# State-space stage of a four-stage block rewritten: x convolution inside the projection, decay triangles by a scan

### What does this kernel compute?

```python
zxbcdt = jnp.einsum('bld,ed->ble', x, W_in)          # z 256, x 256, B 128, C 128, dt 4
dt = jax.nn.softplus(zxbcdt[..., D_INNER + CONV_CH:] + dt_bias)
conv = lax.conv_general_dilated(xBC.transpose(0, 2, 1), conv_w[:, None, :], window_strides=(1,),
                                padding=[(D_CONV - 1, 0)], ..., feature_group_count=CONV_CH)   # 4 taps
xBC = jax.nn.silu(conv + conv_b[None, :, None]).transpose(0, 2, 1)
decay = jnp.exp(dt * A)                              # A = -exp(A_log), one per head, 4 heads
def step(h, inp):
    a_t, dt_t, x_t, B_t, C_t = inp
    h = h * a_t[:, :, None, None] + (dt_t[:, :, None] * x_t)[..., None] * B_t[:, None, None, :]
    y = jnp.einsum('bhpn,bn->bhp', h, C_t)
    return (h, y)
y = ys + D[None, None, :, None] * xs
y = y * jax.nn.silu(z)
y = y * lax.rsqrt(jnp.mean(y * y, axis=-1, keepdims=True) + EPS) * norm_w
return jnp.einsum('ble,de->bld', y, W_out)
```

### Which lines change?

- x is no longer convolved by VectorE. For each tile TensorE multiplies four shifted windows of the normed rows by weights scaled by each tap (`wth`, `wtl`, made once at the start), adds the bias by one matmul, and so leaves the convolved x with rows on partitions. z goes to the same bank. Only B and C keep the old way, their taps now read PSUM, and the first columns of a second half take a saved `tail`.
- The decay triangle is a `tensor_tensor_scan` on VectorE over exp(dt·A) of each row, sent to all partitions by a store to DRAM and a broadcast load, once per batch. GpSimd's `Uh`/`Ul`, two matmuls, the exponential and the masking of B·C are gone.
- softplus is done once per batch on 32 columns, not per half batch on 16; the normed rows are prepared two batches ahead, by ScalarE and GpSimd.
- D·x is made by GpSimd, the part from the state is added to it by four VectorE instructions, and one identity matmul starts the PSUM sum with it (eight matmul instructions with `Ddiag` before). The gate z multiplies straight from PSUM. The state matmuls of a batch's first and last tile that have nothing to do are left out.
- In the order of TensorE the inside-the-chunk matmuls of a tile and its state matmul are now followed by the turn of the same tile (before: of the tile before). The experts' semaphores are shared by both expert stages.

```diff
+            for b in range(B):
+                par = b % 2
+                sp_.wait_ge(s["m_dc"], b + 1)
+                reached(sp_, s["m_db%d" % par], 16 * (b // 2))
+                sp_.dma_start(d_dram[par], dT[:]).then_inc(s["m_dw"], 16)
+                sp_.wait_ge(s["m_dw"], 16 * (b + 1))
+                reached(sp_, s["m_L"], (b - 1) * T)
+                sp_.dma_start(dB[:, par].rearrange("p c t -> p (c t)"), d_dram[par].unsqueeze(0).broadcast_to([P, T * H * P])
+                              ).then_inc(s["m_db%d" % par], 16)
...
-            def steps_of_a(b, hf, c):
-                q = b * 2 + hf
-                pool.wait_ge(s["m_al"], q + 1)
-                reached(pool, s["m_L"], q * HT + c - 1)
-                up = upto.unsqueeze(1).broadcast_to([P, H, P])
-                pool.tensor_tensor(Uh[:, c % 2], up, fp(ahr[:, hf, c, :]).unsqueeze(2).broadcast_to([P, H, P]),
-                                   ALU.mult).then_inc(s["m_U"], 1)
-                pool.tensor_tensor(Ul[:, c % 2], up, fp(alr[:, hf, c, :]).unsqueeze(2).broadcast_to([P, H, P]),
-                                   ALU.mult).then_inc(s["m_U"], 1)
...
+            def scaled_rows(b, t, par):
+
+                n = b * T + t
+                x4 = xb[:, t % 2, 0:DI].rearrange("p (h e) -> p h e", h=H)
+                pool.wait_ge(s["m_xs"], n + 1)
+                reached(pool, s["m_ie"], n - 1)
+                if t == 0:
+                    pool.wait_ge(s["m_dec"], b + 1)
+                pool.tensor_tensor(xdt[:, t % 2], x4, dtv[:, par, t, :].unsqueeze(2).broadcast_to([P, H, HD]),
+                                   ALU.mult).then_inc(s["m_xdt"], 1)
+                pool.tensor_tensor(xD[:, t % 2].rearrange("p (h e) -> p h e", h=H), x4,
+                                   bc[:, R_D:R_D + H].unsqueeze(2).broadcast_to([P, H, HD]), ALU.mult).then_inc(s["m_xD"], 1)
+                if t < T - 1:
+                    pool.wait_ge(s["m_xdt"], n + 1)
+                    reached(pool, s["m_st"], b * (T - 1) + t - 1)
+                    pool.tensor_tensor(xw[:, t % 2], xdt[:, t % 2], dec[:, par, 1, t, :].unsqueeze(2).broadcast_to([P, H, HD]),
+                                       ALU.mult).then_inc(s["m_xw"], 1)
...
+            def rows_norm(b, hf):
+                q = b * 2 + hf
+                act.wait_ge(s["m_nm"], q + 1)
+                reached(act, s["m_tr"], q - 1)
+                for t in range(hf * HT, (hf + 1) * HT):
+                    act.activation(xn[:, t, :], X[:, b * T + t, :], ACT.Identity, bias=nmean[:, t:t + 1],
+                                   scale=rstd[:, t:t + 1]).then_inc(s["m_xn"], 1)
...
+            def decay_rows(b):
+                act.wait_ge(s["m_dq"], b + 1)
+                reached(act, s["m_dw"], 16 * b)
+                act.activation(dT[:, 1:P], PS[0:T * H, 1, 2 * P + 1:3 * P], ACT.Copy).then_inc(s["m_dc"], 1)
...
+            def gates(b, t):
+                n = b * T + t
+                act.wait_ge(s["m_xz"], n + 1)
+                reached(act, s["m_xdt"], n - 1)
+                reached(act, s["m_xD"], n - 1)
+                act.activation(xb[:, t % 2, 0:DI], PS[:, 2, 0:DI], ACT.Silu).then_inc(s["m_xs"], 1)
+                reached(act, s["m_y4"], n - 1)
+                act.activation(zs[:, t % 2, :], PS[:, 2, DI:2 * DI], ACT.Silu).then_inc(s["m_zs"], 1)
...
+            def rows_in(b, t, par):
+
+                n = b * T + t
+                reached(pe, s["m_zs"], n)
+                if t % HT == 0:
+                    pe.wait_ge(s["m_kl"], b * 2 + t // HT + 1)
+                    pe.wait_ge(s["m_kh"], b * 2 + t // HT + 1)
+                pe.matmul(PS[:, 2, 0:DI], ones_r[0:LOW + 1, :], cbx[:], start=True, stop=False)
+                for w in range(TAPS):
+                    c = slice(PADW - PAD + w + t * P, PADW - PAD + w + (t + 1) * P)
+                    mm3(pe, PS[:, 2, 0:DI], kx[:, 0, par, c], kx[:, 1, par, c], wth[:, w, :], wtl[:, w, :],
+                        start=False, stop=(w == PAD))
+                c = slice(PADW + t * P, PADW + (t + 1) * P)
+                mm3(pe, PS[:, 2, DI:2 * DI], kx[:, 0, par, c], kx[:, 1, par, c], wzh[:], wzl[:]).then_inc(s["m_xz"], 1)
...
+            def intra(b, t):
+
+                n = b * T + t
+                if t > 0:
+                    pe.wait_ge(s["m_y1"], b * (T - 1) + t)
+                else:
+                    pe.wait_ge(s["m_xD"], n + 1)
+                reached(pe, s["m_y4"], n)
+                pe.matmul(PS[:, 5, 0:DI], ident, xD[:, t % 2, :], start=True, stop=False)
+                pe.wait_ge(s["m_mt"], n + 1)
+                pe.wait_ge(s["m_xdt"], n + 1)
+                for h in range(H):
+                    m = pe.matmul(PS[:, 5, h * HD:(h + 1) * HD], MT[:, h, :], xdt[:, t % 2, h, :], start=False, stop=(h == H - 1))
+                m.then_inc(s["m_ie"], 1)
+
+            def state(b, t):
+                n = b * T + t
+                pe.wait_ge(s["m_xw"], b * (T - 1) + t + 1)
+                pe.wait_ge(s["m_xb"], n + 1)
+                reached(pe, s["m_h"], b * (T - 1) + t)
+                pe.matmul(PS[:, 6, DI:2 * DI], xb[:, t % 2, DI:DI + P], xw[:, t % 2].rearrange("p h e -> p (h e)"),
+                          start=True, stop=True).then_inc(s["m_st"], 1)
...
-            def front(b, hf, c):
-
-                q = b * 2 + hf
-                n = q * HT + c
-
-                pe.wait_ge(s["m_U"], n * 2 + 2)
-                reached(pe, s["m_lx"], n)
-                pe.matmul(PS[:, 2, :], after_r[:], Uh[:, c % 2], start=True, stop=False)
-                pe.matmul(PS[:, 2, :], after_r[:], Ul[:, c % 2], start=False, stop=True).then_inc(s["m_L"], 1)
-                if c == 0:
...
+                    if more and c == 0:
+                        project(nb, nh, 0, par if hf == 0 else 1 - par)
+                    if more and c == 2:
+                        project(nb, nh, 1, par if hf == 0 else 1 - par)
+                    if not (last and t == T - 1):
+                        rows_in(*follow(b, t, par))
+                    intra(b, t)
+                    if t < T - 1:
+                        state(b, t)
+                    if not last:
+                        if t == 0:
+                            rows_t2(b + 1, 1)
+                        if t == 4:
+                            decay_t(b + 1)
+                    if not (last and t == T - 1):
+                        front(*follow(b, t, par)[:2])
+                    turn(n, t)
...
-            def rows_lo_half(b, hf):
-                q = b * 2 + hf
-                h = slice(hf * HS, (hf + 1) * HS)
-                dve.wait_ge(s["m_xf"], q + 1)
-                dve.wait_ge(s["m_kh"], q + 1)
-                dve.tensor_tensor(kl[:, h], xTf[:, h], fp(kh[:, h]), ALU.subtract).then_inc(s["m_kl"], 1)
...
+            def tap(b, hf, k, w):
+
+                at_n = taps_before(b, hf, k) + w * (1 + hf)
                 if w == 0:
-                    dve.wait_ge(s["m_pj"], j + 1)
-                    dve.wait_ge(s["m_t3"], j + 1)
-                reached(dve, s["m_cn"], j * 3 + w)
-                dve.scalar_tensor_tensor(cv[:, hf, c, :], pj[:, c, hf * HS + w:hf * HS + w + HS], cw[:, c, w:w + 1],
-                                         cv[:, hf, c, :], ALU.mult, ALU.add).then_inc(s["m_cn"], 1)
+                    dve.wait_ge(s["m_t3"], b * 6 + (2 * k + 2 if hf == 0 else 5 + k))
+                reached(dve, s["m_cn"], at_n)
+                d = PAD - w
+                dve.scalar_tensor_tensor(bcv[:, hf, k, d:HS], PS[:, 0, 0:HS - d], cw[:, 2 + k, w:w + 1],
+                                         bcv[:, hf, k, d:HS], ALU.mult, ALU.add).then_inc(s["m_cn"], 1)
+                if hf == 1:
+                    dve.scalar_tensor_tensor(bcv[:, hf, k, 0:d], tail[:, k, w:PAD], cw[:, 2 + k, w:w + 1],
+                                             bcv[:, hf, k, 0:d], ALU.mult, ALU.add).then_inc(s["m_cn"], 1)
...
+            def decay_scan(b, t, par, turn_no):
+
+                n = b * T + t
+                if t == 0:
+                    dve.wait_ge(s["m_db%d" % par], 16 * (turn_no + 1))
+                reached(dve, s["m_mt"], n)
+                dve.tensor_tensor_scan(Lx, dB[:, par, t * H:(t + 1) * H, :].rearrange("p h t -> p (h t)"),
+                                       eye4[:].rearrange("p h t -> p (h t)"), 0.0, ALU.mult, ALU.add).then_inc(s["m_L"], 1)
...
+            def from_state(b, t, par):
+                n = b * T + t
+                dve.wait_ge(s["m_in"], b * (T - 1) + t)
+                dve.wait_ge(s["m_xD"], n + 1)
+                for h in range(H):
+                    e = slice(h * HD, (h + 1) * HD)
+                    m = dve.scalar_tensor_tensor(xD[:, t % 2, e], PS[:, 6, e], dec[:, par, 0, t, h:h + 1], xD[:, t % 2, e],
+                                                 ALU.mult, ALU.add)
+                m.then_inc(s["m_y1"], 1)
+
+            def next_state(b, t):
+                dve.wait_ge(s["m_st"], b * (T - 1) + t + 1)
```

(212 more changed lines are left out.)

801 lines of the change are left out of this document (370 added, 431 removed).

### Where does the old version spend its time?

How to read it: one execution, slowest core, us unless ns; L and a number is a source line. 1 busy time by engine, 2 the same in 40 slices (tenths; PEclk the granted TensorE clock), 3 DMA queues, 4 the chain that set the end, 5 groups by cost and what they waited for, 6 DMA issues and landing times.

```text
span 1710.8 us, 30213 instructions
## 1 busy us (share of the span) xinstructions
PE 1512.2 (88%) x8252; PEld 1236.8 (72%) x8252; DVE 1274.4 (74%) x3565; ACT 988.4 (58%) x1813; POOL 844.3 (49%) x796
## 2 busy tenths in 40 slices
PE   4999999889999999969887888788877999999998
PEld 3888888857777777747676777677666677777776
DVE  4677767567777777668889888888885677777775
ACT  2555555456666666655556655665563566666665
POOL 0301010035555555536656666676673465555554
PEclk9999999979999999968889989998997899999999
DMA  5000000021223212200000000000000233322232
GB/s 159 1 1 0 0 0 0 1 99 61 89 99 99 85 64 98 100 1 1 1 1 1 1 0 1 1 1 1 0 1 12 96 106 111 111 84 89 105 111 68
DMA packets 40407, 79.49 MB, mean 46 GB/s; under 512 B 3937, under 2 KB 23558, under 8 KB 40326
## 3 DMA queue, kind: packets, MB, share of 16 engines
q1 hardware_dynamic: 36284, 76.30, 12.9%
q10 hardware_dynamic: 4042, 2.33, 0.5%
HBM read 73.89 MB, written 4.72 MB: 46 GB/s over the span
## 4 chain that ended last, share of the span: by engine, by line
PE 52%; DVE 21%; issue 13%; ACT 10%; DVEq 2%; DMA 1%; ACTq 1%; POOL 1%; SPq 0%; POOLq 0%
PE PS L249 11%; PE PS L251 10%; PE PS L250 10%; PE PS L780 6%; DVE AF L1495 3%; PE PS L792 3%; ACT AF L560 2%; DVE AF L1340 2%; PE PS L1031 2%; PE PS L1030 2%; DVE PS L1325 2%; ACT AF L528 2%; DVE fst L1245 1%; PE PS L827 1%; DVE fnm L1258 1%
## 5 line engine op out<-in xcount | busy, mean ns | idle before, releaser
L353 POOL TENSOR_TENSOR kl<-AF,kh 128x512 fp32r<-128x512 f32 x288 | 370.6, 1287 | 324.2 <-ACT kh L569 303.2
L1325 DVE SCALAR_TENSOR_TENSOR PS<-PS,b1n,AF 128x512 f32<-128x512 f32 x256 | 194.1, 758 | 140.7 <-ACT AF L560 138.9
L560 ACT ACTIVATE AF<-PS,b1n 128x512 f32<-128x512 f32 x288 | 196.8, 683 | 134.0 <-PE PS L251 130.5
L249 PE MATMUL PS<-AR,w1h 128*128 128x512 f32 x576 | 235.9, 410 | 34.6 <-DVE AF L1340 34.3
L569 ACT ACTIVATE kh<-AF 128x512 fp32r<-128x512 f32 x288 | 181.4, 630 | 87.6 <-PE PS L251 80.3
L251 PE MATMUL PS<-AR,w1l 128*128 128x512 f32 x576 | 229.4, 398 | 0.0
L250 PE MATMUL PS<-AR,w1h 128*128 128x512 f32 x576 | 228.1, 396 | 0.0
L1340 DVE TENSOR_TENSOR AF<-PS,AF 128x512 f32<-128x512 f32 x256 | 177.1, 692 | 14.3 <-DMA AF<-cw_rows 2.6
L1495 DVE SCALAR_TENSOR_TENSOR AF<-AF,cw 128x512 f32<-128x512 f32 x192 | 171.3, 892 | 15.7 <-ACT AF L642 13.8
L249 PEld LDWEIGHTS PS<-AR,w1h 128*128 128x128 f32 x576 | 109.8, 191 | 83.3 <-DVE AF L1340 59.9
L249 PE MATMUL PS<-kh,w2h 128*128 128x512 f32 x288 | 125.3, 435 | 3.5 <-POOL kl L353 3.3
(11 more groups left out here) (246 smaller groups left out, 3655.1 us busy)
## 6 DMA issues: line engine op xcount, KB each, us to landing
AF<-cw_rows SPq DMA_DIRECT2D x128, 512.0 KB, 5.4
X<-in_L_attn_a_Q_dram SPq DMA_DIRECT2D x8, 512.0 KB, 3.7
out_dram<-X SPq DMA_DIRECT2D x16, 256.0 KB, 2.3
AF<-in_L_ffn_rw_dram ACTq DMA_DIRECT2D x1, 1024.0 KB
AF<-in_L_ffn_rw_dram ACTq DMA_DIRECT2D x1, 512.0 KB
cw_rows<-cwT SPq DMA_DIRECT2D x32, 16.0 KB
AF<-in_L_attn_b_W_in_dram ACTq DMA_DIRECT2D x1, 384.0 KB
mk<-in_masks_dram SPq DMA_DIRECT2D x1, 256.0 KB, 3.3
```

The costliest lines, as they stand in the source:

```text
L249: pe.matmul(dst, ah, bh, start=start, stop=False)
L353: pool.tensor_tensor(gl[:, o, :], gw[:, p % 3, :], fp(gh[:, o, :]), ALU.subtract).then_inc(s["f_lo%d" % k], 1)
L560: act.activation(sil[:, o, :], PS[:, 2 * o, :], ACT.Silu, bias=b1[:, ORD[p], 0:1]).then_inc(s["f_s%d" % k], 1)
L1325: m = dve.scalar_tensor_tensor(gw[:, 0, :] if p == 0 else h, h, b1[:, ORD[p], 1:2], sil[:, o, :], ALU.add, ALU.mult)
```

### How long did it take before?

| | |
|---|---|
| time, median of 3 runs | 1706.52 us (1705.22 to 1709.84) |
| profiled execution | 1713.05 us, span 1710.8 us |
| PE busy | 1512.2 us (88%), 8252 instructions |
| DVE busy | 1274.4 us (74%), 3565 |
| ACT busy | 988.4 us (58%), 1813 |
| POOL busy | 844.3 us (49%), 796 |
| first and last matmul of the inside-the-chunk part | 776.6 us, 1302.6 us |
| granted TensorE clock, whole span | 0.947 |

### Did it help?

Slower: a run takes 5.5% more time than it did.

The changed kernel takes 1801.33 us (median of 4 runs, 1793.12 to 1807.75), the kernel before 1707.72 us on the same chip. The ratio is 1.0546, 95% interval 1.0500 to 1.0592: 94 us slower, where I had forecast 20 us faster.

The account below looks back on a forecast made before the run. Order, not work, was to set the pace: TensorE's 5.0 us, VectorE's 0.41 + 0.41 + 2.0 and 0.5 of handovers gave about 7.9 to 8.3 us a tile; predicted 1688 us, 8 in 10 between 1635 and 1740.

Parts of the forecast that it names:

- TensorE's stretch from turn to state: TensorE, each tile: 16 narrow projections 1.8, identity and inside matmuls 1.3, state and inter 0.86, rest 1.0; 5.0 us counted.
- VectorE's from next state to gating: VectorE, each tile: 0.41 + 0.41 us plus an average 2.0 for ten taps, nine softplus instructions, two norms per eight tiles.
- handovers: Between TensorE and VectorE, each tile: passing results from one to the other, put at 0.5 us.
- The way to the other side: Gating to inside matmuls: scan, four state additions, mixing and handovers 0.7 us longer a tile give about 1735 us; slower 0.31.
- VectorE's work per tile: VectorE, 64 tiles: fewer taps, cheaper gating, one addition gone, softplus half as often; near 6 us a tile, scan included.
- TensorE's added work: TensorE, each tile: 13 narrow matmuls at 0.11 us come, 1.4 us, claimed offset by the matmuls and cumulative sums that go.

### Why was the prediction wrong?

**The main cause.** In the changed kernel VectorE takes the next state, for which it needs TensorE's state matmul at the end of the tile, before it does softplus, norms and taps for later tiles. TensorE in turn waits, ahead of its whole next tile, for the gating that stands behind that work. The two stretches add up: 7.4 us on TensorE from the turn (the transposes of the gated rows) to the state matmul, and 2.4 us on VectorE from the next state to the gating, for a tile of 9.6 us. With only the one call on VectorE moved behind softplus, norms and taps, the kernel took 1657.0 us instead of 1801.3 (ratio to the kernel before 0.970 instead of 1.055), with every instruction kept. So all of the 94 us, and 50 more, lie in that order and in what it does to TensorE's clock. The clock's part is about 45 us: with the order kept and TensorE's waits filled by useless matmuls the kernel took 1758.4 us.

**The forecast had this mechanism and mis-sized it.** It said that order and not work sets the pace, and added TensorE's stretch from turn to state (5.0 us), VectorE's from next state to gating (0.41 + 0.41 + 2.0 us) and 0.5 us of handovers. The terms add up to 8.3 us, the upper end of the 7.9 to 8.3 us a tile that it gave. Measured were 9.6 us. Against the 8.5 us that a tile took before in the middle of the stage, 8.3 us would have saved some 13 us, not the 20 to 25 that it gave.

- VectorE's stretch was 2.44 us: forecast a little too long.
- TensorE's stretch was 7.38 us, not 5.0. This is the term that failed. Some 0.75 us of the gap is the clock: with TensorE's idle time filled by matmuls of no use the same stretch took 6.63 us. The other 1.6 us are too low prices. In that kernel, by the distance from each start to the next, the sixteen narrow matmuls that project x and z took 2.29 us (forecast 1.8), identity and inside matmuls 1.34 (1.3), the state matmul and the matmul from the state 1.21 (0.86), and everything else 1.79 (1.0): the turn and the output matmuls 0.97, the wide projections of B and C 0.47 averaged over the tiles, small ones 0.35. The narrow ones had been counted at the 0.11 us at which they follow one another in a row, but the first two distances of a row are longer (0.31 and 0.22 us in the kernel of 1657 us, then 0.12). The state matmul had been counted by its distance from the next, 0.43, but VectorE sees its end after 0.65.
- The clock was not in the sum at all. I took prices at the full clock in a kernel whose stage ran at 0.91, and forecast more waiting without asking what the waiting does. The granted clock of the stage fell to 0.86. The Trainium skill, in TensorE: Matmul & The Clock Gate, section What's actually happening, says that the throttled state is the default and that activity releases it; the run with the filled waits agrees, its clock in the stage rising to 0.98 and its time falling by 2.6% although it did more.

**The way to the other side that I named was a wrong one.** I thought the kernel would be slower if scan, state additions and mixing (the product of decay triangle and B·C) between gating and inside matmuls became the longer side. They took 3.2 us from the start of the gating to the end of the mixing, and TensorE mostly came later than that: its matmuls waited for the mixing once, 4.7 us, in the first tile.

**What was right.** VectorE's work per tile fell, and further than forecast: from 7.1 to 5.4 us a tile, where near 6 had been put. TensorE's added work alone does not explain the loss: the sixteen narrow matmuls stand unchanged in the kernel of 1657 us. But it is no free work either. Leaving nine of them out gave back 48 us in the changed order, and in the kernel of 1657 us TensorE's stretch of 6.57 us and VectorE's of 0.76 still add up to the tile, 7.3 us. What they cost there was not tried.

**What stays open.** Two other edits were expected to break the series and did not. With the turn alone put one tile later the kernel took 1777 us; VectorE then waited 204 us for the output matmul, at the residual addition, instead of 192 for the state matmul. With the projections behind the state matmul it took 1771 us; the wait for the state shrank, and waits for D·x and for the square came. For the first the profile names the reason: with the later turn and the moved call together the kernel took 1765 us and the same wait was 198 us. Neither reason was tested by an edit that removes the new wait. Nor was it tried how much of the remaining sum of 6.6 and 0.8 us a tile could be overlapped.

### What carries over to other kernels?

When an engine's queue holds a wait for another engine's last result and also work that needs no such result, put the work ahead of the wait; look for the first such wait in the queue, for another may take its place when one is removed. A forecast for two engines that hand work to each other is the sum of two stretches, from the receipt of one to its delivery: measure them as whole stretches, first instruction to visible end, and not by distances inside a running row of matmuls. Work that is taken off an engine brings nothing while the stretch in which the other one waits for it is unchanged.

### What did the runs show of the hardware?

- Waits ahead of the turn, 2.1 us a tile on average and 3.7 at the longest, went with a granted clock of 0.86 over 605 us. Useless float32 matmuls of 128x128 in them brought it to 0.98 and the time from 1801 to 1758 us.
- Less TensorE work went with a lower clock, without long waits: with the projections behind the state matmul and nine of sixteen narrow matmuls left out, the granted clock was 0.76 over 548 us (0.90 with all sixteen), though no wait of TensorE's matmuls was longer than 2.3 us. The kernel was still 21 to 29 us faster than with all sixteen.
- The scan of 128x512 took 1.27 us on average against 0.68 for the mixing product of the same size with one operand in PSUM. The Trainium skill, in DVE: opcode table, instruction layouts, handler registers and perf-mode slots, section Datapath and trigger behaviour, says that the built-in scan runs at half throughput; the two numbers agree. In the kernel of 1657 us the same scan averaged 1.43 us; why stays open.
- A broadcast load of 2 MB to all partitions landed 7.0 us after its issue (median of eight). In the changed kernel VectorE waited for it once, 11.6 us ahead of the first scan, and never long after that.
